# The softmax of the router's scores joined to the stage that chooses the tokens

### What is the reference?

```python
def _L1_ffn_ref(x, router_w, router_b, w1, b1, w2, b2):
    B, S, HID, DFF, E, K = (4, 512, 256, 1024, 8, 512)
    xf = x.reshape(-1, h)                       # 2640 tokens of 256
    logits = xf @ router_w + router_b           # 2640 x 8
    scores = jax.nn.softmax(logits, axis=-1)
    G, idx = jax.lax.top_k(scores.T, K)         # each expert takes its 512 best tokens
    toks = xf[idx]
    h1 = jax.nn.relu(jnp.einsum('ekh,ehf->ekf', toks, w1) + b1[:, None, :])
    eo = jnp.einsum('ekf,efh->ekh', h1, w2) + b2[:, None, :]
    contrib = (eo * G[..., None]).reshape(-1, h)
    y = jnp.zeros_like(xf).at[idx.reshape(-1)].add(contrib)
    return y.reshape(b, s, h)
```

### What does the change do?

The block of `scores1` is gone. Its instructions now stand at the head of each engine's list in the block of `choose1`. PE waits for a semaphore that DVE raises after `score`; SP stores `score_rows` after a semaphore of POOL, and issues the two small loads ahead of that wait. DVE's four setup operations stand between the subtraction of the maximum and the wait for the exponential. ACT copies the weights' high part after its exponential, and POOL subtracts the low part after its product.

```diff
@@ -1218,7 +1218,6 @@
                 sb("lo_rows", [128, LO], into=routing),
                 sb("own_expert", [128, E // 2 * HI], into=routing)]
             norm_and_router1(nc, sem, m, d, out)
-            scores1(nc, sem, m)
             choose1(nc, sem, m, d)
         experts1(nc, sem, m, d, out)
 
@@ -2062,59 +2061,20 @@
                     phi(p)
 
 
-def scores1(nc, sem, m):
+def choose1(nc, sem, m, d):
 
     with ExitStack() as ctx:
         def tmp(name, shape, dt=F32):
             return ctx.enter_context(nc.sbuf_tensor(name, shape, dt))
 
+        NB = NBITS // 2
+        bits, block_sums, lo_iota, hi_iota, token, lo_rows, own_expert = m.choice_tables
+        ld = m.choice_tables_in
+
         mx = tmp("s1_max", [TP, NT])
         rsum = tmp("s1_rsum", [TP, NT])
         z = tmp("s1_z", [TP, NT, E])
-        step, exps = sem("s1_step"), sem("s1_exps")
-        ps = m.ps
-        with nc.Block() as block:
-            @block.scalar
-            def _(act):
-                load_table(act, m, ACT.Exp)
-                act.wait_ge(step, 3)
-                act.activation(z[:], z[:], ACT.Exp).then_inc(exps, 1)
-
-            @block.vector
-            def _(dve):
-                def over(a):
-                    return a.unsqueeze(2).to_broadcast([TP, NT, E])
-
-                dve.tensor_tensor(z[:], ps[0:TP, RB, 0:NT * E].rearrange("p (t e) -> p t e", e=E),
-                                  m.rb[:].unsqueeze(1).to_broadcast([TP, NT, E]), ALU.add).then_inc(step, 1)
-                dve.wait_ge(step, 1)
-                dve.tensor_reduce(mx[:], z[:], AX.X, ALU.max).then_inc(step, 1)
-                dve.wait_ge(step, 2)
-                dve.tensor_tensor(z[:], z[:], over(mx[:]), ALU.subtract).then_inc(step, 1)
-                dve.wait_ge(exps, 1)
-                dve.tensor_reduce(mx[:], z[:], AX.X, ALU.add).then_inc(step, 1)
-                dve.wait_ge(step, 4)
-                dve.reciprocal(rsum[:], mx[:]).then_inc(step, 1)
-                dve.wait_ge(step, 5)
-                dve.tensor_tensor(m.score[:].rearrange("p a e r -> p r a e"), z[:].rearrange("p (r a) e -> p r a e", a=2),
-                                  over(rsum[:]).rearrange("p (r a) e -> p r a e", a=2), ALU.mult)
-
-            @block.gpsimd
-            def _(pool):
-                pool.wait_ge(step, 5)
-                pool.tensor_tensor(m.score_rows[:], z[:], rsum[:].unsqueeze(2).to_broadcast([TP, NT, E]), ALU.mult)
-
-
-def choose1(nc, sem, m, d):
-
-    with ExitStack() as ctx:
-        def tmp(name, shape, dt=F32):
-            return ctx.enter_context(nc.sbuf_tensor(name, shape, dt))
-
-        NB = NBITS // 2
-        bits, block_sums, lo_iota, hi_iota, token, lo_rows, own_expert = m.choice_tables
-        ld = m.choice_tables_in
-
+        step, exps, score_done, score_rows_done = sem("s1_step"), sem("s1_exps"), sem("s1_score"), sem("s1_score_rows")
         s2 = tmp("score_by_expert", [ER, EC])
         seen = tmp("at_least", [ER, 3, EC], BF16)
         cand = tmp("candidates", [ER, 2, 4], I32)
@@ -2157,18 +2117,35 @@
         with nc.Block() as block:
             @block.sync
             def _(sp):
-                sp.dma_start(m.xrows.rearrange("(t p) d -> p t d", p=TP)[:, :, D:D + E], m.score_rows[:]).then_inc(m.rows_out, 16)
                 sp.dma_start(m.b1T1[:], d["b1T_1"]).then_inc(m.b1_in, 16)
                 sp.dma_start(m.b21[:], d["b2_1"].unsqueeze(0).to_broadcast([128, E, D])).then_inc(m.b1_in, 16)
+                sp.wait_ge(score_rows_done, 1)
+                sp.dma_start(m.xrows.rearrange("(t p) d -> p t d", p=TP)[:, :, D:D + E], m.score_rows[:]).then_inc(m.rows_out, 16)
                 sp.wait_ge(m.rows_out, 16 * (1 + 6 + 6 * len(PairRows.store_groups)))
 
             @block.vector
             def _(dve):
+                def over(a):
+                    return a.unsqueeze(2).to_broadcast([TP, NT, E])
+
+                dve.tensor_tensor(z[:], ps[0:TP, RB, 0:NT * E].rearrange("p (t e) -> p t e", e=E),
+                                  m.rb[:].unsqueeze(1).to_broadcast([TP, NT, E]), ALU.add).then_inc(step, 1)
+                dve.wait_ge(step, 1)
+                dve.tensor_reduce(mx[:], z[:], AX.X, ALU.max).then_inc(step, 1)
+                dve.wait_ge(step, 2)
+                dve.tensor_tensor(z[:], z[:], over(mx[:]), ALU.subtract).then_inc(step, 1)
                 dve.memset(cand[:, 0, 0:1], 0).then_inc(init, 1)
                 dve.memset(cnts[:], float(TOPK)).then_inc(init, 1)
                 dve.memset(ones[:], 1.0).then_inc(init, 1)
                 dve.wait_ge(ld, 16 * 7)
                 dve.tensor_copy(cand[:, 0, 1:4], bits[:, 0, 1:4]).then_inc(init, 1)
+                dve.wait_ge(exps, 1)
+                dve.tensor_reduce(mx[:], z[:], AX.X, ALU.add).then_inc(step, 1)
+                dve.wait_ge(step, 4)
+                dve.reciprocal(rsum[:], mx[:]).then_inc(step, 1)
+                dve.wait_ge(step, 5)
+                dve.tensor_tensor(m.score[:].rearrange("p a e r -> p r a e"), z[:].rearrange("p (r a) e -> p r a e", a=2),
+                                  over(rsum[:]).rearrange("p (r a) e -> p r a e", a=2), ALU.mult).then_inc(score_done, 1)
                 dve.wait_ge(s2_ps, 1)
                 dve.tensor_copy(s2[:], ps[0:ER, S2, 0:EC]).then_inc(s2_sb, 1)
                 dve.wait_ge(init, 4)
@@ -2230,6 +2207,9 @@
 
             @block.gpsimd
             def _(pool):
+                pool.wait_ge(step, 5)
+                pool.tensor_tensor(m.score_rows[:], z[:], rsum[:].unsqueeze(2).to_broadcast([TP, NT, E]), ALU.mult)\
+                    .then_inc(score_rows_done, 1)
                 for j in range(4):
                     w = slice(j * 512, (j + 1) * 512)
                     pool.wait_ge(m.w_high, j // 2 + 1)
@@ -2238,6 +2218,9 @@
 
             @block.scalar
             def _(act):
+                load_table(act, m, ACT.Exp)
+                act.wait_ge(step, 3)
+                act.activation(z[:], z[:], ACT.Exp).then_inc(exps, 1)
                 act.wait_ge(m.ring_in[0], 32)
                 for j in range(2):
                     w = slice(j * 1024, (j + 1) * 1024)
@@ -2252,6 +2235,7 @@
 
             @block.tensor
             def _(pe):
+                pe.wait_ge(score_done, 1)
                 for a in range(2):
                     last = pe.transpose(ps[0:ER, S2, a * TP:(a + 1) * TP],
                                         m.score[:, a].rearrange("p e r -> p (e r)"), m.ident[0:TP, 0:TP])
```

More of the change, by code:

```diff
@@ L2062, in _ @@
                     phi(p)
-def scores1(nc, sem, m):
-    with ExitStack() as ctx:
-        def tmp(name, shape, dt=F32):
-            return ctx.enter_context(nc.sbuf_tensor(name, shape, dt))
-        mx = tmp("s1_max", [TP, NT])
-        rsum = tmp("s1_rsum", [TP, NT])
-        z = tmp("s1_z", [TP, NT, E])
-        step, exps = sem("s1_step"), sem("s1_exps")
-        ps = m.ps
-        with nc.Block() as block:
-            @block.scalar
-            def _(act):
-                load_table(act, m, ACT.Exp)
-                act.wait_ge(step, 3)
-                act.activation(z[:], z[:], ACT.Exp).then_inc(exps, 1)
-            @block.vector
-            def _(dve):
-                def over(a):
-                    return a.unsqueeze(2).to_broadcast([TP, NT, E])
-                dve.tensor_tensor(z[:], ps[0:TP, RB, 0:NT * E].rearrange("p (t e) -> p t e", e=E),
-                                  m.rb[:].unsqueeze(1).to_broadcast([TP, NT, E]), ALU.add).then_inc(step, 1)
-                dve.wait_ge(step, 1)
-                dve.tensor_reduce(mx[:], z[:], AX.X, ALU.max).then_inc(step, 1)
-                dve.wait_ge(step, 2)
-                dve.tensor_tensor(z[:], z[:], over(mx[:]), ALU.subtract).then_inc(step, 1)
-                dve.wait_ge(exps, 1)
-                dve.tensor_reduce(mx[:], z[:], AX.X, ALU.add).then_inc(step, 1)
-                dve.wait_ge(step, 4)
-                dve.reciprocal(rsum[:], mx[:]).then_inc(step, 1)
-                dve.wait_ge(step, 5)
-                dve.tensor_tensor(m.score[:].rearrange("p a e r -> p r a e"), z[:].rearrange("p (r a) e -> p r a e", a=2),
-                                  over(rsum[:]).rearrange("p (r a) e -> p r a e", a=2), ALU.mult)
-            @block.gpsimd
-            def _(pool):
-                pool.wait_ge(step, 5)
-                pool.tensor_tensor(m.score_rows[:], z[:], rsum[:].unsqueeze(2).to_broadcast([TP, NT, E]), ALU.mult)
 def choose1(nc, sem, m, d):
@@ L2116, in choose1 @@
         ld = m.choice_tables_in
+        mx = tmp("s1_max", [TP, NT])
+        rsum = tmp("s1_rsum", [TP, NT])
+        z = tmp("s1_z", [TP, NT, E])
+        step, exps, score_done, score_rows_done = sem("s1_step"), sem("s1_exps"), sem("s1_score"), sem("s1_score_rows")
         s2 = tmp("score_by_expert", [ER, EC])
```

### Where does the old version spend its time?

One profiled execution on the slowest core, in us unless ns is written; L12 is line 12 of the kernel. 1 busy time (PEld: TensorE's weight loads), 2 busy tenths in 40 slices (PEclk: granted clock), 3 DMA queues, 4 the chain that ended last, 5 costly groups with the idle time before them and its releaser, 6 DMA issues. The chain is left out here.

```text
span 1018.3 us, 18973 instructions
## 1 busy us (share of the span) xinstructions
PE 852.7 (84%) x6148; PEld 726.1 (71%) x6149; DVE 683.9 (67%) x1622; ACT 572.4 (56%) x1490; POOL 242.6 (24%) x243
## 2 busy tenths in 40 slices
PE   7589999999997943999999975958741299999995
PEld 5478888888886832888888863734741279988885
DVE  6668888888786653767676733479647566666762
ACT  4749898898985623455555533451520355556661
POOL 1211111101110011333333320046020225545422
PEclk9879999999999956999999996978555589999998
DMA  9294000000000644556565617300620135555511
GB/s 329 71 267 172 0 0 0 0 0 0 0 1 12 172 88 150 189 169 192 158 203 160 201 21 189 149 1 1 179 88 0 28 120 131 128 129 127 127 21 21
DMA packets 72548, 101.71 MB, mean 100 GB/s; under 512 B 13320, under 2 KB 59945, under 8 KB 72201
## 3 DMA queue, kind: packets, MB, share of 16 engines
q1 hardware_dynamic: 60761, 85.10, 26.3%
q0 software_dynamic: 11520, 15.88, 8.6%
q10 hardware_dynamic: 224, 0.20, 0.1%
HBM read 81.52 MB, written 21.87 MB: 102 GB/s over the span
## 5 line engine op out<-in xcount | busy, mean ns | idle before, releaser
L993 ACT ACTIVATE probs<-psum,neg_max 128x165 f32<-128x165 f32 x384 | 139.6, 484 | 24.8 <-DVE neg_max L896 24.0
L1605 ACT ACTIVATE e_hT<-psum,b1T 128x128 f32<-128x128 f32 x224 | 61.0, 383 | 98.2 <-PE psum L1557 98.2
L896 DVE TENSOR_REDUCE neg_max<-psum 128x3 f32<-128x495 f32 x128 | 85.4, 668 | 42.4 <-PE psum L783 40.5
L1567 PE MATMUL psum<-w,e_hT 128*128 x448 | 101.4, 379 | 1.1 <-ACT e_hT L1605 1.1
L2398 PE MATMUL psum<-e_xT,e_w_parts 128*128 128x512 f32 x384 | 93.3, 402 | 2.1 <-DVE e_xT L2465 2.1
L2411 PE MATMUL psum<-e_w_parts,e_hT_high 128*128 128x256 f32 x512 | 94.0, 284 | 0.0
L1549 PE MATMUL psum<-w_split,e_xT 128*128 128x512 f32 x336 | 85.6, 404 | 7.4 <-DVE e_xT L1637 5.0
L1567 PEld LDWEIGHTS psum<-w,e_hT 128*128 128x128 f32 x448 | 83.0, 190 | 11.5 <-issue 1.3
L2436 ACT ACTIVATE e_h<-psum,e_b1T 128x512 f32<-128x512 f32 x64 | 44.1, 689 | 82.2 <-PE psum L2398 75.7
L2398 PEld LDWEIGHTS psum<-e_xT,e_w_parts 128*128 128x128 f32 x384 | 73.3, 193 | 19.7 <-issue 2.5
L2411 PEld LDWEIGHTS psum<-e_w_parts,e_hT_high 128*128 128x128 f32 x512 | 80.3, 192 | 0.0
(11 more groups left out here) (309 smaller groups left out, 1906.2 us busy)
## 6 DMA issues: line engine op xcount, KB each, us to landing
w_raw<-in_w SPq DMA_DIRECT2D x28, 1024.0 KB, 4.9
expert_w<-in_w SPq DMA_DIRECT2D x16, 1024.0 KB, 7.4
w<-in_w SPq DMA_DIRECT2D x8, 1024.0 KB, 11.3
h<-h SPq DMA_DIRECT2D x4, 720.0 KB, 7.8
h<-h SPq DMA_DIRECT2D x4, 600.0 KB, 6.2
text<-in_txt SPq DMA_DIRECT2D x4, 512.0 KB, 10.7
out<-h SPq DMA_DIRECT2D x2, 1024.0 KB
patches<-in_patches SPq DMA_DIRECT2D x4, 384.0 KB, 4.7
```

Of the source, the lines that this page charges most:

```text
L896: dve.tensor_reduce(nmax[:, u % 4, :], ps[:, ST + u % 4, 0:3 * SEQ] .rearrange("p (s t) -> p s t", s=3), AX.X, ALU.max, negate=True)\
L993: x = act.activation(p[:, u % 4, :, s], ps[:, ST + u % 4, s * SEQ:(s + 1) * SEQ], ACT.Exp, bias=nmax[:, u % 4, s:s + 1])
L1567: last = pe.matmul(ps[:, YB + n, 0:D], hT[:, c, :], w2f[:, bass.ds(e * (FK * D) + c * D, D)], start=(c == 0), stop=(c == FK - 1))
L1605: last = act.activation(hT[:, f * 4 + c, :], ps[:, TB + f, c * 128:(c + 1) * 128], ACT.Gelu, bias=b1T[:, bass.ds(e * FK + f * 4 + c, 1)])
```

### What were the times without the change?

| what | us |
|---|---|
| median of 3 runs | 1023.09 (1022.65 to 1023.53) |
| the profiled execution, and its span | 1020.06, 1018.3 |
| block of `scores1`: first instruction to end of POOL's product | 748.77 to 751.93 |
| block of `choose1`: first instruction of PE to the row list | 752.60 to 805.34 |
| DVE's four setup operations (L2167 to L2171), first start to end | 752.63 to 753.02 |
| transposes L2256, copy `score_by_expert` L2173, first count L2180 | 752.60, 753.24, 753.78 |
| start of counting rounds one, two and three | 753.78, 756.65, 759.09 |
| first gather of `experts1`, its first matmul L2398 | 806.39, 817.23 |

### What did the forecast say?

The prediction took the router's serial path of scores, transposes and VectorE's threshold search, where nothing overlaps, as the bound. Boundary 0.8 plus weight split 0.4 gave 1.2 us less: 1021.9 us, range 1020.7 to 1022.9.

### Did it help?

Change in run time: -0.29%.

The changed kernel takes 1019.51 us (median of 13 runs, 1018.63 to 1022.33) against 1022.75 us for the kernel before in the same comparison (13 runs). The ratio is 0.9971, with an interval of 0.9962 to 0.998, which is 3.0 us less (2.0 to 3.9); the two medians alone differ by 3.2. The forecast was 1.2 us less, and 1019.5 lies under its range.

The account below looks back on a forecast made before the run.

Parts of the forecast that it names:

- both forecast terms: Router's scores and threshold search: 0.8 us from removing the block boundary, 0.4 us from an earlier weight split.
- faster by over 0.2%: Outcome class for the whole kernel's time, given a chance of 0.2; within 0.2% had 0.75.
- the block boundary costs 0.8 us: Between scores and transposes: a semaphore instead of the boundary starts the transposes near 751.78, not 752.60; 0.8 us gained.
- The four setup operations: VectorE's 0.39 us of setup moves into its 0.64 us wait for the exponential, so it costs nothing.
- the ORs held by GpSimd's weight split: Search rounds one and two: earlier GpSimd pieces let ORs hide behind TensorE's wait; up to 0.7 us, half counted.
- moves layer 1's experts forward by as much: After the threshold search: whatever starts the search earlier brings the gathers and all layer 1's experts forward equally.
- The feared slower outcome: GpSimd's earlier pieces hold score copy and counts, round three at 761.4, time 1025.4 us; slower by over 0.2%: chance 0.05.

### Why was the prediction wrong in size, and where the 3.0 us come from?

The forecast was 1021.9 us (1020.7 to 1022.9), 1.2 us less than before; the kernel takes 1019.51 us, 3.0 us less (ratio 0.9971, 0.9962 to 0.998). The direction came as forecast, and both forecast terms were there; one of them was entered at half its size, and a third was missing. The outcome that came, faster by over 0.2%, had been given a chance of 0.2.

**The main cause: with the block boundary gone and the ORs no longer held, layer 1's first expert starts 1.8 to 1.9 us earlier after the softmax of the router's scores, and with this start TensorE's clock rises a step earlier too, which gives 0.7 us more.** The first expert's first matmul comes 66.55 us after the first softmax instruction instead of 68.42 us (66.57 instead of 68.37 in a second pair of traces), and from softmax to end two traces of each kernel give 266.7 and 266.8 us against 269.5 and 269.4.

**The step that held: the block boundary costs 0.8 us.** The prediction put a semaphore between the scores and their transposes at 0.05 to 0.1 us, and that is what it took (753.71 to 753.77). With one block the transposes start 0.53 us after the start of the product that gives the scores instead of 1.36 us: 0.83 us gained. The four setup operations did fit in VectorE's wait for the exponential. With the ORs free in both, a kernel of two blocks took 55.72 us from the softmax to the row list and the changed kernel 54.63: 1.1 us less, of which the boundary is 0.8 and an idle time named below 0.2.

**The step that was mis-sized: the ORs held by GpSimd's weight split, counted as "up to 0.7 us" and entered with 0.4.** In each round of the threshold search VectorE forms the next candidates by an OR, and beside GpSimd's split of the expert's weights the first two ORs were held. Freeing them gave 0.73 us: in rounds one and two the OR takes 0.28 and 0.40 us instead of 1.20 and 0.85, and what is left of it hides behind the wait for TensorE's sum. The alignment came out as the trace of before had implied, with ORs just ahead of the ends of GpSimd's pieces. The cost itself was shown in the old layout: with two blocks kept and GpSimd's pieces moved between the ORs, the ORs took 0.17 us and the expert started 0.7 us earlier. The Trainium skill, "SBUF — State Buffer", section "SBUF: two separate sides", calls the pair of ports that VectorE and GpSimd share an exclusive lock: of a VectorE operation with two SBUF inputs and a GpSimd operation that reads SBUF, the one that starts first has the pair for its whole instruction, and the other waits. The traces agree: the OR reads two SBUF tiles and was held until a piece of GpSimd's ended (756.21 beside 756.16, worked out from four equal pieces), and so was that product when three more sums put it behind GpSimd's start (1.34 us instead of 0.47), while the counts, which read one tile and a number for each row, took 0.46 us beside GpSimd's pieces as without them.

**The step that failed: "moves layer 1's experts forward by as much".** It took the experts' own time as unchanged, a term of nothing without a reason. Their start did move about as far as the search did (1.5 us at the third count, 1.9 at the first matmul), but the first expert also became shorter. TensorE's clock is at 1.2 GHz all through the choice of tokens and rises to 2.4 GHz during the first expert's 48 matmuls. These took 13.76 and 13.82 us before, and 13.08 and 13.07 after: 0.7 us, in the same instructions (two traces of each kernel). Before, 5.15 us of them ran at half clock, after 3.60; half of the 1.55 us between is 0.8 us, which is about what was gained. The 48 matmuls of the second expert, at full clock, take 11.2 us in both kernels. The rise does not follow the first matmul at a fixed distance. In eight traces it came at one of two times after the softmax: 70.2 to 70.3 us where the first expert matmul started at 66.1 to 66.6, and 73.5 to 73.7 where it started at 67.7 to 69.0. With one block and a path made longer on purpose, the matmuls started at 69.0 and the clock rose at 73.7; with two blocks and one round of the search left out, they started at 66.1 and the clock rose at 70.2. The start decides, and the number of blocks doesn't.

**The small rest.** The round from third count to row list is 0.2 us shorter (the four traces of kernels with two blocks have one idle time of 0.22 us between two VectorE operations there, those of after have none), and the gathers bring the first matmul 0.1 to 0.2 us sooner (12.08 us from the row list, now 11.92; 12.04 and 11.94 in the second traces). Together: 0.83 + 0.73 + 0.7 + 0.2 + 0.1 = 2.6 us, beside 2.6 to 2.8 from the softmax to the end in the traces. Why the two small ones moved was not tried. The timed runs give 3.0 (2.0 to 3.9) and include what lies ahead of the softmax, where the traces do not stand for them: there the traces of after are 1.7 to 2.8 us longer than those of before, of which 1.65 to 1.69 us fall to twelve matmuls near 32 us that ran under the lower clock in every trace of one block and in none of two. Why is open.

The feared slower outcome, a time of 1025.4 us with GpSimd's earlier pieces holding the copy of the scores and the counts too, didn't come: the copy took 0.40 us and the counts 0.46 in both kernels.

### What carries over to other kernels?

A microsecond taken off a serial stretch that ends in dense matmuls under the lower clock may be worth more or less than a microsecond: look at the granted clock in short stretches around the first matmuls, before and after, and take the time of that group as a term of the sum. Here 0.7 us saved by freeing the ORs alone gave 0.4 to 0.5 us by the traces, while a round of 2.26 us left out gave 2.9 to 3.0. A trace is one execution: compare its time with the median before taking its parts for those of all runs, as both traces of before lay 2.7 to 2.8 us under it. When VectorE runs beside GpSimd, list its operations that read two SBUF tiles and put GpSimd's pieces between them; the length of such an operation in the trace minus its usual length is the cost, less what the next wait hides.

### What did the runs show of the hardware that was not expected?

- The clock's rise keeps step with the program, and not with the first matmul that would need it: 70.2 or 73.6 us after the softmax, within 0.1 us, although that softmax itself started anywhere from 748.8 to 752.0 us in the span. The fall ahead of it kept as close a distance: 32.1 to 32.3 us before the softmax in all eight traces. The Trainium skill, "TensorE: Matmul & The Clock Gate", section "What's actually happening", says that the watch on TensorE's activity is free-running and doesn't start again with a kernel. The traces agree that it doesn't start with the first matmul; that the rise kept its distance from the softmax in all eight runs is more order than a watch with no tie to the program would give, and the measurement decides.
- The time from a VectorE operation's end to the start of what waits for it differs from place to place: TensorE started 0.06 us after the scores (753.71 to 753.77), GpSimd 0.14 us after the OR with its pieces held for the ORs (757.01 to 757.15), but 0.47 us after the copy with its pieces held for that (755.99 to 756.46). VectorE itself waited 0.15 us after that copy in after and 0.49 us in the kernel of the longer path. The cause of the longer ones is open.
- One round of the search, the thirteenth, lost time that came and went with edits that didn't touch it: 0.22 us between two VectorE operations in the four traces of two blocks, nothing in the two of after, and 0.36 us more of waiting for TensorE's sum (0.89 instead of 0.53) in the kernel of one block with a longer path. It repeated in the two traces of before; its cause is open.
- Twelve matmuls near 32 us, in code that no kernel here changed, took 2.80 us in the four traces of two blocks and 4.45 to 4.49 us in the four of one block, where TensorE's granted clock was 0.50 in the middle of them. The cause is open.
